# Message pass of a graph network: window store and load on the sync engine, new orders within a step

## What was changed

The stores and loads of the window are issued by the sync engine instead of ScalarE, in the list that also issues the loads of the edges; those are now issued by the step four ahead, after a first round before the loop, so the edge arrays on the host are longer by four groups. TensorE does chunks 2 and 3 of the segment sum in one piece right after the first edge products, ahead of the counts. VectorE does the add later in a step. ScalarE evicts counts in other portions, the last two between the halves of gelu.

```diff
--- before.py
+++ after.py
@@ -432,19 +432,19 @@
     held = [both[h * WIN:(h + 1) * WIN, :] for h in range(2)]
     win_in, win_out, added = semaphores(nc, m, "win", ["in", "out", "added"])
 
-    def store(act, s, k):
-
-        act.wait_ge(added, s + 1)
-        carry(act, m["went"][1])
-        low = nc.scalar.value_load(m["low"][0:1, bass.ds(s, 1)], min_val=0, max_val=sh.NP)
-        act.dma_start(acc[bass.ds(low, WIN), :], held[k % 2]).then_inc(win_out, 16)
-
-    def load(act, s, k):
-
-        wait_for(act, win_out, s * 16)
-        carry(act, m["went"][1])
-        low = nc.scalar.value_load(m["low"][0:1, bass.ds(s, 1)], min_val=0, max_val=sh.NP)
-        act.dma_start(held[k % 2], acc[bass.ds(low, WIN), :]).then_inc(win_in, 16)
+    def store(sp, s, k):
+
+        sp.wait_ge(added, s + 1)
+        carry(sp, m["went"][2])
+        low = nc.sync.value_load(m["low"][0:1, bass.ds(s, 1)], min_val=0, max_val=sh.NP)
+        sp.dma_start(acc[bass.ds(low, WIN), :], held[k % 2]).then_inc(win_out, 16)
+
+    def load(sp, s, k):
+
+        wait_for(sp, win_out, s * 16)
+        carry(sp, m["went"][2])
+        low = nc.sync.value_load(m["low"][0:1, bass.ds(s, 1)], min_val=0, max_val=sh.NP)
+        sp.dma_start(held[k % 2], acc[bass.ds(low, WIN), :]).then_inc(win_in, 16)
 
     def add(dve, s, k):
 
@@ -452,8 +452,8 @@
         dve.wait_ge(win_in, s * 16 + 16)
         nc.vector.tensor_tensor(held[k % 2], held[k % 2], ps_sum[k % 2], ALU.add).then_inc(added, 1)
 
-    def stored(act):
-        act.wait_ge(win_out, 16 * sh.G)
+    def stored(sp):
+        sp.wait_ge(win_out, 16 * sh.G)
 
     return store, load, add, stored, added, [win_in, win_out, added]
 
@@ -511,7 +511,7 @@
                 sp.dma_start(m["counts"][h][bass.ds(at, 1), :, :].rearrange("o p w -> p (o w)"),
                              counts[:, h, 0:sh.NT, :].rearrange("p b w -> p (b w)")).then_inc(counts_out[h], 16)
 
-            def step(s, i, k, h, at):
+            def edges(s, k):
 
 
                 wait_for(sp, var_ok, s - (RING - 1))
@@ -522,11 +522,30 @@
                              ).then_inc(edges_in[k], 16)
                 sp.dma_start(ea_n[:, k, :, :], a["ea_n"][bass.ds(s * P, P), :].rearrange("p (t d) -> p t d", t=TG)
                              ).then_inc(edges_in[k], 16)
+
+            def step(s, i, k, h, at):
+                if not isinstance(s, int):
+                    store(sp, s - 4, k)
+                if not isinstance(s, int) or s >= 3:
+                    load(sp, s - 3, k + 1)
+                edges(s + RING, k)
                 if k == RING - 1 and not isinstance(s, int):
                     keep_counts(i, 1 - h, at if h else at - 1)
+            for k in range(RING):
+                edges(k, k)
             for h in range(2):
                 sp.sem_inc(counts_out[h], 16)
             double_ring_steps(sp, sh.G, step)
+            store(sp, sh.G - 4, 0)
+            load(sp, sh.G - 3, 1)
+            store(sp, sh.G - 3, 1)
+            load(sp, sh.G - 2, 2)
+            store(sp, sh.G - 2, 2)
+            load(sp, sh.G - 1, 3)
+            store(sp, sh.G - 1, 3)
+            stored(sp)
+            for k in range(RING):
+                sp.wait_ge(edges_in[k], 48 * (sh.G // RING + 1))
             keep_counts(sh.CN, 0, sh.CN // 2)
             for h in range(2):
                 sp.wait_ge(counts_out[h], 16 * ((sh.CN + 1 - h) // 2) + 16)
@@ -600,21 +619,17 @@
                         count(i - 1, RING - 1, first, last)
 
                 edge_part(s, i, k, (0, 1))
-                count_part(0, 2)
                 if not isinstance(s, int):
-                    segment_sum(s - 4, k, (2, ))
-                count_part(2, 4)
-                if not isinstance(s, int):
-                    segment_sum(s - 4, k, (3, ))
-                count_part(4, 5)
+                    segment_sum(s - 4, k, (2, 3))
+                count_part(0, 3)
                 edge_part(s, i, k, (2, 3))
+                count_part(3, 5)
+                if not isinstance(s, int) or s >= 3:
+                    segment_sum(s - 3, (k - 3) % RING, (0, ))
                 count_part(5, 7)
                 if not isinstance(s, int) or s >= 3:
-                    segment_sum(s - 3, (k - 3) % RING, (0, ))
-                count_part(7, 8)
-                if not isinstance(s, int) or s >= 3:
                     segment_sum(s - 3, (k - 3) % RING, (1, ))
-                count_part(8, 9)
+                count_part(7, 9)
 
             pe.sem_inc(summed, RING)
             ring_steps(pe, sh.G, step)
@@ -743,8 +758,6 @@
                 root_shift(pair)
                 join(s, i, k, 1)
                 root_guess(pair)
-                if not isinstance(s, int):
-                    add(dve, s - 4, k)
                 root_square(pair, 0)
                 place(s - 2, (k - 2) % RING)
                 root_times(pair, 0)
@@ -754,6 +767,8 @@
                 root_square(pair, 1)
                 var_products(s, i, k)
                 root_times(pair, 1)
+                if not isinstance(s, int):
+                    add(dve, s - 4, k)
                 var_dot(s)
                 root_step(pair, 1)
                 var_row(s, k)
@@ -775,16 +790,16 @@
                 scale(s - 2, kl, pair, 0)
                 join(s, i, k, 1)
                 scale(s - 2, kl, pair, 1)
-                if not isinstance(s, int):
-                    add(dve, s - 4, k)
                 place(s - 2, (k - 2) % RING)
                 scale(s - 2, kl, pair, 2)
                 join(s, i, k, 2)
                 scale(s - 2, kl, pair, 3)
                 join(s, i, k, 3)
                 var_products(s, i, k)
+                if not isinstance(s, int):
+                    add(dve, s - 4, k)
+                var_dot(s)
                 shift(s - 2, kl, 2)
-                var_dot(s)
                 shift(s - 2, kl, 3)
                 var_row(s, k)
                 var_eps(s, k)
@@ -836,8 +851,8 @@
                     if t % CHUNK == CHUNK - 1:
                         ins.then_inc(multiplied, 1)
 
-            def gelu(s, k):
-                for c in range(NC_CH):
+            def gelu(s, k, chunks=range(NC_CH)):
+                for c in chunks:
                     act.wait_ge(scaled, s * NC_CH + (c + 1))
                     h = hid[:, k, c * CHUNK:(c + 1) * CHUNK, 0:H]
                     nc.scalar.activation(h, h, ACT.Gelu).then_inc(activated, 1)
@@ -864,32 +879,22 @@
                     elif not isinstance(s, int):
                         evict(i - 1, RING - 1, 1 - h, at if h else at - 1, first, last)
 
-                evict_part(0, 2)
+                evict_part(0, 3)
                 if k % 2 and (not isinstance(s, int) or s >= 2):
                     multiply(s - 2, (k - 2) % RING, pair)
-                evict_part(2, 5)
-                if not isinstance(s, int):
-                    store(act, s - 4, k)
-                evict_part(5, 9)
+                evict_part(3, 7)
                 if k % 2 == 0 and (not isinstance(s, int) or s >= 2):
                     multiply(s - 2, (k - 2) % RING, pair)
-                if not isinstance(s, int) or s >= 3:
-                    load(act, s - 3, k + 1)
                 if not isinstance(s, int) or s >= 2:
-                    gelu(s - 2, (k - 2) % RING)
+                    gelu(s - 2, (k - 2) % RING, (0, 1))
+                evict_part(7, 9)
+                if not isinstance(s, int) or s >= 2:
+                    gelu(s - 2, (k - 2) % RING, (2, 3))
             double_ring_steps(act, sh.G, step)
             evict(sh.CN - 1, RING - 1, 0, sh.CN // 2, 0, 9)
-            store(act, sh.G - 4, 0)
-            load(act, sh.G - 3, 1)
-            store(act, sh.G - 3, 1)
-            load(act, sh.G - 2, 2)
             for g in (sh.G - 2, sh.G - 1):
                 multiply(g, g % RING, sh.G // 2 - 1)
                 gelu(g, g % RING)
-            store(act, sh.G - 2, 2)
-            load(act, sh.G - 1, 3)
-            store(act, sh.G - 1, 3)
-            stored(act)
     return [*edges_in, *own, *win_sems]
...
+    ge = g + RING
...
```

More of the change, by code:

```diff
@@ L1887, in lay_out @@
     dst = np.concatenate([dst, np.full(pad, n, dst.dtype)])
-    ea = np.concatenate([edge_attr, np.zeros((pad, ED), edge_attr.dtype)])[0:g * GE]
+    ge = g + RING
+    ea = np.concatenate([edge_attr, np.zeros((ge * GE - e, ED), edge_attr.dtype)])
     xp = np.concatenate([x, np.zeros((nt * P - n, D), x.dtype)])
@@ L1896, in lay_out @@
         "in_dst_cols": c(dst.reshape(sh.GC, TG, P).transpose(2, 0, 1)),
-        "in_ea_n": c(ea.reshape(g, TG, P, ED).transpose(0, 2, 1, 3).reshape(g * P, TG * ED)),
-        "in_ea_t": c(ea.reshape(g, TG // QK, QK, P, ED).transpose(0, 2, 4, 1, 3).reshape(g * P, TG // QK * P)),
+        "in_ea_n": c(ea.reshape(ge, TG, P, ED).transpose(0, 2, 1, 3).reshape(ge * P, TG * ED)),
+        "in_ea_t": c(ea.reshape(ge, TG // QK, QK, P, ED).transpose(0, 2, 4, 1, 3).reshape(ge * P, TG // QK * P)),
         "in_xt": c(xp.T),
```

## The computation

```python
row, col = edge_index
msg_in = concatenate([x[row], edge_attr], axis=-1)          # 128 + 32 features per edge
h = gelu(layernorm(msg_in @ W1 + b1, g1, be1))              # 256 wide, exact gelu
msg = h @ W2 + b2
agg = segment_sum(msg, col, num_segments=12500)             # edges are sorted by col
u = gelu(layernorm(concatenate([x, agg]) @ Wu + bu, gu, beu))
x = layernorm(x + u + x)
...
norm = dinv[src] * dinv[dst]                                # second layer
for W, b, g, be in ((W0, b0, g0, be0), (W1, b1, g1, be1)):
    h = relu(batchnorm(segment_sum((h @ W)[src] * norm, dst) + b, g, be))
```

## Baseline

| what | value |
|---|---|
| time, median of 3 | 9807.92 us (9801.3 to 9819.2) |
| the profiled execution | 9805.07 us, span 9803.3 us |
| VectorE (DVE) busy | 5688.4 us, 58% of the span |
| TensorE matmul (PE) busy | 7510.0 us, 77% |
| GpSimd (POOL) busy | 5499.4 us, 56% |
| ScalarE (ACT) busy | 3402.2 us, 35% |

### Profiler output for the unedited kernel

One profiled execution on the slowest core, in us unless ns is written; L12 is line 12 of the kernel. 1 busy time (PEld: TensorE's weight loads), 2 busy tenths in 40 slices (PEclk: granted clock), 3 DMA queues, 4 the chain that ended last, 5 costly groups with the idle time before them and its releaser, 6 DMA issues. The chain is left out here.

```text
span 9803.3 us, 178473 instructions
## 1 busy us (share of the span) xinstructions
PE 7510.0 (77%) x42663; PEld 3458.9 (35%) x42663; DVE 5688.4 (58%) x15055; ACT 3402.2 (35%) x7109; POOL 5499.4 (56%) x5563
## 2 busy tenths in 40 slices
PE   4777777777777777777777774999999579999982
PEld 3222222222222222222222253444444244444441
DVE  5888888888888888888888866111111131111114
ACT  2555555555555555555555534000000020000002
POOL 0655555555555555555555521766666247666650
PEclk8888888888888888888888887999999789999995
DMA  5555555555555556555655554877777568777883
GB/s 196 182 185 178 184 179 181 181 181 182 178 185 177 186 175 187 175 188 175 187 175 188 175 166 162 256 249 247 245 244 244 135 215 257 250 248 248 252 218 100
DMA packets 1011073, 1939.60 MB, mean 198 GB/s; under 512 B 242422, under 2 KB 843759, under 8 KB 996592
## 3 DMA queue, kind: packets, MB, share of 16 engines
q1 hardware_dynamic: 621334, 1090.82, 33.0%
q0 software_dynamic: 266496, 757.95, 28.0%
q10 hardware_dynamic: 122560, 83.43, 2.9%
HBM read 1535.57 MB, written 396.02 MB: 197 GB/s over the span
## 5 line engine op out<-in xcount | busy, mean ns | idle before, releaser
L545 POOL DMA_INDIRECT msg_rows<-table,msg_idx x3232 | 3279.2, 1015 | 2216.7 <-DVE msg_hid L711 913.7
L1071 PE MATMUL conv_ps_dense<-conv_adj,split 128*128 128x484 bf16 x14112 | 3028.0, 374 | 180.4 <-DMA conv_adj<-counts 85.9
L1036 POOL DMA_INDIRECT conv_rows<-conv_table,conv_idx x2304 | 2201.7, 956 | 1569.9 <-issue 739.9
L590 PE MATMUL msg_ps_count<-msg_code_marks,msg_row_marks 128*128 128x363 bf16 x6666 | 1667.4, 365 | 1518.4 <-DVE msg_code_marks L736 1371.4
L854 ACT ACTIVATE msg_counts<-msg_ps_count 128x363 bf16<-128x363 f32 x3333 | 1596.8, 504 | 1900.3 <-PE msg_ps_count L590 1774.7
L574 PE MATMUL msg_ps_sum<-msg_hid,msg_onehot 128*64 128x257 f32 x6464 | 1976.9, 437 | 14.4 <-ACT msg_hid L843 14.4
L1071 PEld LDWEIGHTS conv_ps_dense<-conv_adj,split 128*128 128x128 bf16 x14112 | 1352.4, 97 | 1729.2 <-issue 179.1
L1094 DVE TENSOR_TENSOR cols<-cols,conv_ps_dense 128x11 f32 x2112 | 353.2, 167 | 1940.4 <-DVE cols L1094 1294.3
L590 PEld LDWEIGHTS msg_ps_count<-msg_code_marks,msg_row_marks 128*128 128x128 bf16 x6666 | 504.7, 106 | 2732.7 <-issue 1820.4
L1670 ACT ACTIVATE cols<-cols,colc 128x896 f32<-128x896 f32 x28 | 29.1, 1041 | 3551.4 <-DVE cols L1677 3551.2
L638 DVE TENSOR_TENSOR msg_rows<-msg_rows,msg_ps_e 128x576 f32<-128x576 f32 x1616 | 1204.7, 746 | 40.8 <-PE msg_ps_e L562 25.7
(11 more groups left out here) (212 smaller groups left out, 3408.8 us busy)
## 6 DMA issues: line engine op xcount, KB each, us to landing
conv_adj<-counts SPq DMA_DIRECT2D x1344, 423.5 KB
counts<-msg_counts SPq DMA_DIRECT2D x101, 2964.5 KB, 9.7
msg_ea_t<-in_ea_t SPq DMA_DIRECT2D x404, 128.0 KB
msg_ea_n<-in_ea_n SPq DMA_DIRECT2D x404, 128.0 KB
msg_rows<-table,msg_idx POOLq DMA_INDIRECT x3232, 3.0
conv_rows<-conv_table,conv_idx POOLq DMA_INDIRECT x2304
msg_window<-acc ACTq DMA_DIRECT2D x404, 64.2 KB
acc<-msg_window ACTq DMA_DIRECT2D x404, 64.2 KB
```

Of the source, the lines that this page charges most:

```text
L545: nc.gpsimd.indirect_dma_start(rows[:, k, t, :], None, m["table"], bass.IndirectOffsetOnAxis(idx[:, k * TG + t:k * TG + t + 1], axis=0)).t ...
L590: ins = nc.tensor.matmul(ps_count[:, n % 2, 0:MW], row_marks[:, 2 * p + j, :], code_marks[:, p - PAIRS_OF[k][0], j, c * MW:(c + 1) * MW], ...
L1036: nc.gpsimd.indirect_dma_start(rows[:, r, t, :], None, m["conv_table"][layer], bass.IndirectOffsetOnAxis(idx[:, r * TG + t:r * TG + t + 1] ...
L1071: last = nc.tensor.matmul(ps_dense[k][:, 0:dense], m["split"][:, c * CH_B + b, q * D:(q + 1) * D], adj[:, n % A_RING, :, :, b * SW:(b + 1) ...
```

## Measured

New time over old: 0.9339, so faster.

The changed kernel takes 9158.98 us (median of 3, 9155.57 to 9167.65) against 9807.92 us before: a ratio of 0.9339, with a 95% interval of 0.9317 to 0.936, or 649 us less. The profiled execution has a span of 9165.9 us against 9803.3 us. The forecast was 9,075 us, from 8,950 to 9,350 us.

The account below looks back on a forecast made before the run. The prediction took VectorE, 83% busy, to bound the message pass. Removing the add's 838 us wait gives about 8,970 us; an estimated 100 us for new waits led to the forecast of 9,075 us, between 8,950 and 9,350 us.

Parts of the forecast that it names:

- The hole was in front of the add: In VectorE's message pass, the add waits for the segment sum's last product: 838.1 us over 404 adds, 2.07 us each.
- The sum fits into TensorE's idle time: On TensorE, chunks 2 and 3 ahead of the first count fill idle time of 5.88 and 1.52 us in two steps.
- Moving store and load to the sync engine: Frees ScalarE, 56% busy and not the bound, of issuing; leaves a step's length for the round trip; no size given.
- the prediction's sum: Per step on VectorE, 13.6 us less the add's 2.07 us wait is 11.5 us; all 838 us gone gives about 8,970.
- The later add helps: On VectorE, the add set some work later in the step should help take away its wait; no separate size given.
- The joins' price: Tighter counts waiting for evictions on TensorE, and joins of chunks 2 and 3 waiting for edge products: 0.25 us a step, 100 us.

## Review

### Why the prediction was right, and which step of it missed

**The hole was in front of the add: right.** VectorE bounded the message pass, and its one large hole was the wait of the window's add for the segment sum, 838.1 us over 404 adds. After the change that wait is 7.3 us and the kernel is 649 us faster (9807.92 to 9158.98 us). In the profiles, VectorE's idle time at the add and at the joins and its busy time together fell by 660 us, and the span by 637 us.

**The sum fits into TensorE's idle time: right.** Chunks 2 and 3 run in one piece of 1.95 us before the marks arrive; TensorE's wait for the marks fell from 1371.4 to 566.5 us.

**Moving store and load to the sync engine was given no price: wrong.** The prediction said that it frees ScalarE of issuing, "which is not the bound", and leaves a step's length for the round trip, and credited all of the 838 us to the sum's new place and the later add. The move brought about as much as the sum's new place. With TensorE's new order alone the kernel took 9559.3 us, only 249 us less: the wait for the sum fell to 10.1 us, and the add waited 346.3 us for its window's load instead, which ScalarE issued late. With the move to the sync engine alone it took 9566.85 us, 227 us less. With both, and nothing else of the change, it took 9222.32 us, 571 us less, and the wait for the load was 23.7 us. With the new orders of TensorE and VectorE but store and load left on ScalarE it took 9740.75 us, 67 us less. ScalarE was 56% busy, but it works its list in order, and a store that waits there for the add holds back the evictions that TensorE's counts need: in that last kernel it stood idle for 2.56 us until the add had ended and the store was issued, and evicted the next count only then.

So the main cause of the measured outcome is the pair: the sum ahead of the counts, and store and load out of ScalarE's list. Together they make 571 of the 649 us. The remainder, some 63 to 78 us, came with VectorE's later add and ScalarE's new portions of evictions, which were not separated from each other on top of the pair.

That the number came out is in part luck: by the prediction's sum the two new orders would have brought the 838 us without the move as well, and they brought 67. The change held the piece that the sum had not priced.

**The later add helps: not by itself.** The prediction counted it as a second help against the wait. With the add alone moved later in the old kernel, the time was 11026.93 us, a ratio of 1.1245. Beside the pair, with ScalarE's new portions, the add's own wait fell from 54.3 to 23.9 us.

**The joins' price: right in kind, too small.** An estimate of 100 us was set against new waits at the joins, VectorE's additions of the edge products; their idle time grew by 146.5 us (40.8 to 187.3) and VectorE's busy time by 16.8 us. The waits came with TensorE's new order: for edge products the joins waited 25.7 us before and 4.9 us with the move to the sync engine alone, but 197.5 us with TensorE's order alone, 178.8 us with the pair and 168.2 us after the change. Most of it is at the third join of every second step, whose edge products stand behind three counts. The time ended 84 us above the forecast of 9,075 us, inside its range; the terms of the sum, 8,970 and 100, make 9,070. That ScalarE's new waits for the store of the counts (306.7 us) cause the joins' wait was put to the test by issuing that store three steps earlier: ScalarE's waits went, the joins' did not (205.3 us), and the kernel took 9246.4 us. Why it became slower was not settled.

### What to carry to other kernels

Before pricing the removal of a wait, look for the next wait behind it: here the load of the window came, in every second step, not long ahead of the sum (an estimated 2.2 us in one step read), and taking the wait for the sum away alone showed 346.3 us of waiting for the load. An engine that is not the bound still matters when its in-order list holds a DMA issue that waits on the bounding engine; everything behind it, here the evictions that feed TensorE, waits along. Before moving the consumer of a wait later, see what queues behind the thing that it releases: with the add alone moved later, that was the store in ScalarE's list, and the kernel took 11026.93 us.

### What was not expected of the hardware

Moving a 0.42 us add later in VectorE's list (in odd steps with one short reduction beside it) cost 12.45% of the whole time, through the in-order lists of three engines: ScalarE's store and evictions waited for it, TensorE's counts for them, and VectorE's joins for the edge products behind the counts. And a small store took longer when a large one had been issued ahead of it. The timeline of the changed kernel, sync engine's issues (counts store of 2964.5 KB, then store and load of the window of 64.2 KB each, twice):

```profile
4000.33 0.37 SPq L511 DMA_DIRECT2D counts<-msg_counts  x1
...
4005.90 0.54 SPq L440 DMA_DIRECT2D acc<-msg_window  x1
...
4013.38 0.52 SPq L447 DMA_DIRECT2D msg_window<-acc  x1
...
4019.15 0.53 SPq L440 DMA_DIRECT2D acc<-msg_window  x1
...
4023.65 0.52 SPq L447 DMA_DIRECT2D msg_window<-acc  x1
```

The load waits for the end of the store: it is issued 7.48 us after the store's issue where the counts went out 5.57 us before that, and 4.50 us after it one step later. Over the stretch from 500 to 5,000 us the load followed the first store behind the counts after 6.12 to 9.76 us (93 cases, median 8.44), and every other store after 2.87 to 4.85 us (278 cases, median 3.32). With the counts' store issued three steps earlier, in another place of the list, the slow store was again the first behind it: a median of 5.30 us with a lead of some 9.5 us, against 3.07 us for the others. Whether the small store queues behind the large one or shares the DMA engines with it was not separated. The late place of the add leaves room for the wait; neither add of this stretch waits.
